# Attention output in one PSUM bank by four units, the projection a batch later, biases as rows of ones, in-place residual, loops written out

**Profiler page.** The page is one execution under the profiler, slowest core; times in us unless marked ns, Lnnn a source line. Parts: engine busy times, 40 slices in busy tenths (PEclk is TensorE's granted clock), DMA queues, the critical chain, the costliest instruction groups (busy, mean ns, idle before and its releaser), DMA issues.

```text
span 210.0 us, 4153 instructions
## 1 busy us (share of the span) xinstructions
PE 160.6 (76%) x1496; PEld 91.6 (44%) x1496; DVE 135.8 (65%) x317; ACT 107.3 (51%) x157; POOL 81.9 (39%) x104
## 2 busy tenths in 40 slices
PE   0730071687997987987997999878947999999983
PEld 0100031423443534544344445343414688878773
DVE  1269679729369588497596695694859396755302
ACT  2000004057997695886885987968960312323220
POOL 8005823736328047065064220350390756070000
PEclk9999999999999999999999999999995899999998
DMA  4876996000000000000000000000000000101101
GB/s 95 262 196 172 364 415 169 2 0 0 3 2 0 3 0 3 0 0 0 0 0 0 5 0 3 0 2 3 0 0 0 3 0 3 58 0 59 56 0 56
DMA packets 4559, 10.15 MB, mean 48 GB/s; under 512 B 826, under 2 KB 3090, under 8 KB 4432
## 3 DMA queue, kind: packets, MB, share of 16 engines
q1 hardware_dynamic: 4206, 9.89, 14.6%
q10 hardware_dynamic: 336, 0.05, 0.1%
HBM read 8.72 MB, written 1.22 MB: 47 GB/s over the span
## 4 chain that ended last, share of the span: by engine, by line
PE 41%; DVE 22%; issue 13%; ACT 9%; DMA 8%; POOL 4%; DVEq 1%; SPq 1%; ACTq 0%
PE ps_o L1196 10%; PE ps_s L1183 8%; PE ps_o L1073 6%; DMA xall<-in_x 5%; ACT pTs L541 4%; PE ps_x L999 4%; PE ps_x L1100 4%; PE ps_s L1058 3%; DVE qst L739 2%; DVE xT L700 2%; PE ps_x L1171 2%; POOL z2s L458 2%; DMA mbc<-mod_rows 2%; ACT sq L505 2%; DVE bst L641 2%
## 5 line engine op out<-in xcount | busy, mean ns | idle before, releaser
L541 ACT ACTIVATE pTs<-ps_s,escale 128x1024 f32<-128x1024 f32 x64 | 69.6, 1114 | 25.7 <-PE ps_s L1058 25.6
L1073 PE MATMUL ps_o<-pTs,v 128*32 128x256 f32 x512 | 41.4, 405 | 5.8 <-ACT pTs L541 5.6
L596 ACT ACTIVATE late<-ps_s 120x512 f32<-120x512 f32 (+1 forms) x20 | 11.9, 596 | 27.2 <-PE ps_s L1183 27.2
L383 POOL COPY v<-raw 128x288 f32<-128x288 f32 x8 | 4.5, 560 | 50.8 <-PE ps_o L1073 36.4
L1058 PE MATMUL ps_s<-qT,kT 32*128 32x256 f16 x256 | 23.4, 281 | 0.4 <-ACT pTs L541 0.4
L1196 PE MATMUL ps_o<-w_sb,late 120*128 120x144 f32 (+1 forms) x160 | 20.8, 287 | 0.7 <-ACT late L596 0.7
L1196 PEld LDWEIGHTS ps_o<-w_sb,late 120*128 120x128 f32 (+1 forms) x160 | 19.9, 190 | 1.2 <-ACT late L596 1.2
L1073 PEld LDWEIGHTS ps_o<-pTs,v 128*32 128x32 f32 x512 | 10.9, 110 | 20.2 <-issue 8.7
L1183 PE MATMUL ps_s<-late,w1s 110*120 110x512 f16 (+1 forms) x80 | 19.6, 399 | 0.0
L548 ACT ACTIVATE oT<-ps_o 128x256 f32<-128x256 f32 x32 | 12.3, 386 | 10.5 <-PE ps_o L1073 10.5
L705 DVE TENSOR_REDUCE ssum<-sq 128x64 f32<-128x576 f32 x8 | 6.0, 753 | 17.4 <-ACT sq L505 17.4
(11 more groups left out here) (110 smaller groups left out, 287.2 us busy)
## 6 DMA issues: line engine op xcount, KB each, us to landing
mbc<-mod_rows SPq DMA_DIRECT2D x8, 576.0 KB, 8.5
xall<-in_x SPq DMA_DIRECT2D x1, 1152.0 KB, 9.7
late<-in_w SPq DMA_DIRECT2D x1, 990.0 KB
out<-late SPq DMA_DIRECT2D x3, 288.0 KB, 2.2
z2s<-in_w_qkv SPq DMA_DIRECT2D x1, 742.5 KB
pTs<-in_w_mod SPq DMA_DIRECT2D x1, 486.0 KB
w_sb<-in_w SPq DMA_DIRECT2D x1, 337.5 KB
out<-late SPq DMA_DIRECT2D x2, 144.0 KB, 1.8
```

The source lines that it names most:

```text
L541: nc.scalar.activation(pT[u % NP].rearrange("p g n -> p (g n)"), ps_s[:, 2 * (u % 2):2 * (u % 2) + 2, :].rearrange("p a n -> p (a n)"), AC ...
L596: nc.scalar.activation(hT[k % 2][0:FW[f], f, :], ps_s[0:FW[f], (NF * k + f) % 4, :], ACT.Gelu_apprx_tanh, scale=UNSCALE).then_inc(gelued, 1)
L1073: mm = nc.tensor.matmul(ps_o[SLOT * g:SLOT * (g + 1), j % 2, 0:N], v[par][:, i, h, :], pT[u % NP][:, g, :], start=(i == 0), stop=(i == I - 1))
```

**Old kernel.**

| what | us |
|---|---|
| median of 3 runs | 212.95 |
| the profiled execution | 212.15 |
| its span, first to last instruction | 210.0 |
| TensorE busy in it | 160.6 |
| VectorE busy | 135.8 |
| ScalarE busy | 107.3 |
| GpSimd busy | 81.9 |

**Task.**

```python
mod = jax.nn.swish(c) @ w_mod + b_mod
sh_msa, sc_msa, g_msa, sh_mlp, sc_mlp, g_mlp = jnp.split(mod, 6, axis=1)
xn = _ln(x) * (1 + sc_msa[:, None, :]) + sh_msa[:, None, :]
qkv = xn @ w_qkv + b_qkv                       # then split into q, k, v by heads
q = _ln(q, g_q)
k = _ln(k, g_k)
attn = jax.nn.softmax(jnp.einsum('bhqd,bhkd->bhqk', q, k) * HD ** (-0.5), axis=-1)
o = jnp.einsum('bhqk,bhkd->bhqd', attn, v)
o = o.transpose(0, 2, 1, 3).reshape(B, N, H) @ w_proj + b_proj
x = x + g_msa[:, None, :] * o
xn2 = _ln(x) * (1 + sc_mlp[:, None, :]) + sh_mlp[:, None, :]
h = jax.nn.gelu(xn2 @ w1 + b1, approximate=True)
x = x + g_mlp[:, None, :] * (h @ w2 + b2)
```

**Modification.**

- `values` of four units go to one bank of `ps_o` (bank 1), units 0, 1 to its first half and 2, 3 to its second; ScalarE copies the whole bank, 128 x 512, twice per batch. Unit 0 or 4 waits for the copy of the four before. Bank 0 of `ps_o` becomes the place of the transposed x and of the projection.
- `project`, `projected` and `residual` of a batch run one iteration later (n-2 in iteration n). On TensorE `transpose_x` moves ahead and `make_qkv` to the end of the iteration, the waits for `xT_out` and kT go; on VectorE `stack` moves to the front, `channels` ahead of `split_q`, `xT_out` behind `q_out`.
- The biases `b_proj` and `b2` become a further row of the weights, against a row of ones in `o_ch` and `hT`; the rows GAB and GMB, `bias_in` and the addition of GMB go. `mbc` has six rows in place of eight.
- x1 is written into `xall` in place, its statistics straight into `bst`; `keep` and the copies go.
- `standardise` of the loop becomes two `tensor_scalar` (subtract, multiply) of 128 x 144.
- The hardware loops are written out.
- In batch 7 `early_roots` stands behind exponential 3, and `aggregate(early)` on VectorE behind `projected(5)`, `normalise(6)` and `residual(5)`.

The diff, cut to its core:

```diff
-MODS = 8
-A1, A2, B1, B2, GA, GM, GAB, GMB = range(MODS)
+MODS = 6
+A1, A2, B1, B2, GA, GM = range(MODS)
...
+        def proj_bank(n):
+
+            return ps_o[:, 0, :] if n < B - 2 else ps_x[:, 1, :]
...
-            sp.dma_start(wp_sb[:], w_proj).then_inc(ld_w, 16)
-
-            sp.wait_ge(set_dve.sem, set_dve.after(0, "mGB"))
+            sp.dma_start(wp_sb[0:HT], w_proj).then_inc(ld_w, 16)
+            sp.dma_start(wp_sb[HT:HT + 1, 0, :], b_proj.rearrange("(o c) -> o c", o=1)).then_inc(ld_w, 16)
+
+            sp.wait_ge(set_dve.sem, set_dve.after(0, "mG"))
...
+            sp.wait_ge(ld_w, 48)
+            sp.dma_start(w2_sb[FW[-1]:FW[-1] + 1, NF - 1, :], b2.rearrange("(o c) -> o c", o=1)).then_inc(b2_row, 16)
...
+                if S is prep:
+                    for i in range(I):
+                        t = b * I + i
+                        nc.gpsimd.tensor_scalar(z[:, i, :], xall[:, b, i * H:(i + 1) * H], mv[:, t, 0:1], rstd[:, t:t + 1],
+                                                ALU.subtract, ALU.mult).then_inc(S.pool.sem, 1)
+                    return
...
-            def bias_in(b):
-
-                nc.gpsimd.tensor_tensor(xb(b), xb(b), mb(b, GAB), ALU.add).then_inc(biased, 1)
...
-            def keep(n):
-
-                pool.wait_ge(post_dve.sem, post_dve.after(n, "x1"))
-                nc.gpsimd.tensor_copy(xb(n), x1[:]).then_inc(kept, 1)
...
-                xk = xall[:, 2 * k:2 * k + 2, :].rearrange("p b (i c) -> p b i c", i=I)
-                nc.gpsimd.tensor_tensor(xk, xk, m2(k, GMB), ALU.add).then_inc(res_pool, 1)
...
-            act.dma_start(bias2[:, 0, :], b_proj.rearrange("(o c) -> o c", o=1).broadcast_to([B, H])).then_inc(ld_b, 16)
-            act.dma_start(bias2[:, 1, :], b2.rearrange("(o c) -> o c", o=1).broadcast_to([B, H])).then_inc(ld_b, 16)
...
-            def output(n, j, par):
-
-                act.wait_ge(summed, n * U + (2 * j + 2))
-                nc.scalar.activation(oT[par][:, j, :], ps_o[:, j % 2, 0:N], ACT.Copy).then_inc(o_out, 1)
+            def output(n, pair, par):
+
+                act.wait_ge(summed, n * U + 4 * (pair + 1))
+                nc.scalar.activation(oT[par][:, 2 * pair:2 * pair + 2, :].rearrange("p j n -> p (j n)"), ps_o[:, 1, :],
+                                     ACT.Copy).then_inc(o_out, 1)
...
-                    output(n - 1, 3, 1 - par)
+                    output(n - 1, 1, 1 - par)
                 if makes:
                     roots(n + 1, prep)
                 exponentials(n, 1)
+                exponentials(n, 2)
+                exponentials(n, 3)
                 if not makes:
                     early_roots()
-                exponentials(n, 2)
+                exponentials(n, 4)
                 output(n, 0, par)
-                exponentials(n, 3)
-                exponentials(n, 4)
-                output(n, 1, par)
                 exponentials(n, 5)
                 exponentials(n, 6)
-                output(n, 2, par)
                 exponentials(n, 7)
...
+            nc.vector.memset(o_ch[64:HT + 1], 1.0).then_inc(o_ones, 1)
+            nc.vector.memset(hT[0][FW[-1]:FW[-1] + 1, NF - 1, :], 1.0).then_inc(h_ones, 1)
...
-            nc.vector.tensor_tensor(mrow[:, GAB:GAB + 2, :], m3[:, :, 2, :], bias2[:], ALU.mult).then_inc(D.sem, 1)
...
-                dve.wait_ge(biased, n + 1)
-                dve.wait_ge(kept, n)
-                nc.vector.tensor_tensor(x1[:], xb(n), xt[:], ALU.add).then_inc(post_dve.sem, 1)
-                dve.wait_ge(post_dve.sem, post_dve.after(n, "x1"))
+                nc.vector.tensor_tensor(xb(n), xb(n), xt[:], ALU.add).then_inc(res_dve.sem, 1)
+                dve.wait_ge(res_dve.sem, res_dve.after(n, "x1"))
                 for i in range(I):
-                    nc.vector.bn_stats(bst2[:, i, :], x1[:, i, :]).then_inc(post_dve.sem, 1)
-                dve.wait_ge(post_dve.sem, post_dve.after(n, "bn1"))
-                nc.vector.tensor_copy(bst[:, ds(n * I, I), :], bst2[:]).then_inc(post_dve.sem, 1)
+                    nc.vector.bn_stats(bst[:, n * I + i, :], xall[:, n, i * H:(i + 1) * H]).then_inc(res_dve.sem, 1)
 
             def iteration(n, par, first=False, makes=True, ahead=True):
 
+                if ahead and not first:
+                    stack(n + 2, prep)
                 if makes:
                     sums(n + 1, prep)
-                if ahead:
+                if ahead and first:
                     stack(n + 2, prep)
+                if n >= 2:
+                    projected(n - 2)
                 if makes:
                     norm_qk(n + 1, prep)
                 if not first:
                     normalise(n - 1)
                 if makes:
                     split_k(n + 1, prep)
-                if makes:
-                    split_q(n + 1, prep)
-                if ahead:
-                    xT_out(n + 2, prep)
                 if not first:
                     channels(n - 1)
                 if makes:
+                    split_q(n + 1, prep)
                     k_out(n + 1, prep, 1 - par)
                     q_out(n + 1, prep, 1 - par)
-                if not first:
-                    projected(n - 1)
-                    residual(n - 1)
-
+                if ahead:
+                    xT_out(n + 2, prep)
+                if n >= 2:
+                    residual(n - 2)
...
+            projected(B - 3)
+            normalise(B - 2)
+            residual(B - 3)
             aggregate(early)
-            normalise(B - 2)
...
+            nc.vector.memset(hT[1][FW[-1]:FW[-1] + 1, NF - 1, :], 1.0).then_inc(h_ones, 1)
...
-                if i == 0 and (is_later(n) or j >= 2):
-                    pe.wait_ge(o_out, n * JG + (j - 1))
+                if u % 4 == 0 and n * 2 + u // 4 > 0:
+                    pe.wait_ge(o_out, n * 2 + u // 4)
                 for g in range(4):
                     h = 8 * (j // 2) + 4 * (g % 2) + 2 * (j % 2) + g // 2
-                    mm = nc.tensor.matmul(ps_o[SLOT * g:SLOT * (g + 1), j % 2, 0:N], v[par][:, i, h, :],
+                    mm = nc.tensor.matmul(ps_o[SLOT * g:SLOT * (g + 1), 1, (j % 2) * N:(j % 2 + 1) * N], v[par][:, i, h, :],
                                           pT[u % NP][:, g, :], start=(i == 0), stop=(i == I - 1))
...
                 scores(n, 1, par)
-                values(n, 0, par)
+                if n >= 2:
+                    project(n - 2)
                 scores(n, 2, par)
                 if makes:
                     qkv_used(n + 1, prep)
                 if not first:
                     transpose_o(n - 1, 1 - par)
+                values(n, 0, par)
+                if ahead:
+                    if n >= 2:
+                        pe.wait_ge(gated, n - 1)
+                    transpose_x(n + 2, prep)
                 values(n, 1, par)
                 scores(n, 3, par)
                 values(n, 2, par)
+                scores(n, 4, par)
                 if not first:
                     transpose_o_tok(n - 1)
-                if ahead:
-                    transpose_x(n + 2, prep)
-                scores(n, 4, par)
                 values(n, 3, par)
                 scores(n, 5, par)
                 if makes:
-                    if ahead:
-                        pe.wait_ge(prep.x.sem, prep.x.after(n + 2, "xT"))
-                    else:
-                        pe.wait_ge(post_dve.sem, post_dve.after(n - 1, "o"))
                     transpose_k(n + 1, prep)
                 values(n, 4, par)
+                scores(n, 6, par)
                 if makes:
                     if not first:
                         pe.wait_ge(post_dve.sem, post_dve.after(n - 1, "och"))
                     transpose_q(n + 1, prep)
-                scores(n, 6, par)
-                if not first:
-                    if makes:
-                        pe.wait_ge(prep.dve.sem, prep.dve.after(n + 1, "kT"))
-                    project(n - 1)
                 values(n, 5, par)
                 scores(n, 7, par)
                 if makes:
                     scores(n + 1, 0, 1 - par)
+                values(n, 6, par)
                 if ahead:
-                    if not first:
-                        pe.wait_ge(gated, n)
                     pe.wait_ge(prep.dve.sem, prep.dve.after(n + 1, "qT"))
                     make_qkv(n + 2, prep)
-                values(n, 6, par)
...
             scores(n, 1, par)
-            pe.wait_ge(gated, n - 1)
+            project(n - 2)
             values(n, 0, par)
```

More of the change, by code:

```diff
@@ L426, in iteration @@
                     modulate(n + 3, prep)
-                    bias_in(n + 3)
-                if keeps:
-                    keep(n - 2)
-            iteration(0, 0, keeps=False)
+            iteration(0, 0)
             for b in range(4, B):
                 pool.wait_ge(mod_bc[b], 16)
-            iteration(1, 1, keeps=False)
-            with pool.Fori(1, 2) as it:
+            iteration(1, 1)
+            for it in range(1, 2):
```

(9 more changed lines are left out.)

67 lines of the change are left out of this document (31 added, 36 removed).

**After the run.** Change in run time: -4.5%.

The changed kernel takes 204.14 us (median of 4 runs, 203.3 to 205.73) against 214.0 for the kernel before in the same session: 0.955 of its time, with a 95% interval of 0.945 to 0.965. The forecast was 205.5, within 201 to 210. The profiled execution took 205.73 (span 203.9), the longest of the four. It is compared here with the profiled execution before (212.15, span 210.0).

A forecast was written before the change was run, and what follows sets the result against it. A ring of waits through VectorE's `xT_out` and TensorE's transposes of k bounds the loop. -5.4 - 2.3 - 1.0 - 1.0 + 2.2 = -7.5 takes 212.15 to 204.65; 0.80 for the median gives 205.5, range 201 to 210.

The forecast's parts named there:

- The loop: Batches 2 to 5: TensorE nearly full without the wait for `xT_out`, 13.1 us a batch, 5.4 us less in all.
- The start: Before batch 0: the split of q of batch 0 gets faster without `bias_in` beside it; 1.0 us less.
- the four tight places: Loop points without slack: `transpose_o` and values 4 behind output copies, next scores 0 behind q out, `make_qkv` behind `xT_out`; hence 13.1, not 12.8.
- The tail: Batch 7 and layer norm: `early_roots` waits for later statistics, `modulate2(0)` starts 3.3 us later, `stack2(0)`'s cast saves 1.1; +2.2 us.
- The split of q: VectorE in the loop: with GpSimd done before it, first operation 0.45 us instead of 0.92, second 0.5 instead of 0.97.
- the second rival: Split of q keeps its slow price, batches 2 to 5 take 14.0 us, total 209.1; chance 0.16.
- Batch 0: First batch: left as it is, 0 us, because its new order matches the old in all that waits there.
- Batch 1: No projection yet, but TensorE waits for the output copy at `transpose_o`: 12.5 us against 14.84, 2.3 less.
- Batch 6: No `transpose_x` or `make_qkv`; bounded by ScalarE and GpSimd's weights operation, 12.0 to 13.7; taken as 13.0 us, 1.0 less.
- the tail's clock: TensorE's wait for `stack2(0)` shrinks only from 4.5 to about 4.1 us, so the 0.50 clock behind it stays.
- The first rival: The clock stays up in the tail and 1.5 us come back, total 204.0; chance 0.16.
- The third rival: Values 0 and 4 wait for the single output bank's copy, 3.4 us longer a batch, total 226; chance 0.16.

The follow-up runs named there:

- the last two kernels: Changed kernel with `w1_h` and `w1s` made earlier: 200.54 us; the same plus 119 matmuls into a free bank: 195.39 us.
- the last kernel: Changed kernel with `w1_h` and `w1s` made earlier and 119 unread matmuls filling TensorE's waits: 195.39 us, 0.915 of the kernel before.
- the first repetition: The changed kernel again, no edit, in a further session: 203.39 us (span 201.6).
- the second repetition: The changed kernel again, no edit, in another further session: 205.44 us (median of 4), ratio 0.958 to the kernel before.

**Why the prediction came out as it did.**

**Right, and for its reasons.** The loop: 13.12 us against 13.1, TensorE without a gap, and the wait for `xT_out` gone; with that wait put back, all of the gain is lost. The start: 1.2 us less against 1.0, and the split of q of batch 0 went from 1.05 + 0.97 to 0.45 + 0.50 us as forecast. (The start of one and the same kernel differs by about 1 us between executions, so the total alone would not show it.) Of the four tight places the one that bit is the next scores 0 behind q out. The output copy takes 0.599 us (0.596 was taken). The tail by its steps: `modulate2(0)` starts 9.45 us behind the first exponential of batch 7 (9.3 forecast), ScalarE stands 0.73 us in front of `early_roots` (about 1), the collision with `w1s` stays (4.24 us), the cast takes 0.76 (0.9), the sum is +2.3 (+2.2).

**Right in size, wrong in the step.** The split of q was to fall to 0.45 and 0.5 us. The first did; the second stays at 0.98 in batches 2 to 4, because GpSimd's modulation still runs beside it. That was half of the second rival's condition, and yet nothing of its 14.0 us came. Batch 5 shows why: there the operation takes 0.50, and the batch is 13.12 all the same. With the first half fast, the second is no longer on the path; it ends at 81.91, and the transposes of q start at 82.07, behind scores 6. What both halves at the slow price would cost was not run. GpSimd's `tensor_scalar` of 128x144 was taken as 0.35 us, between 0.16 by scaling the one large row and 0.44, half of the row that it replaces; it takes 1.16 in the mean and 0.94 in the loop. So the standardisation got no cheaper: 1.88 us a pair in the loop against 0.88 + 0.76 = 1.64 for the two operations that it replaces. Nothing hung on it.

**Mis-sized terms.** Batch 0 was left at 0 and read +2.1 in the profile; -1.0 in another run of the same kernel. The term should have been a range of about 3 us, and the profile before already showed it: the units of values there change from 1.08 to 0.64 us inside batch 0. Batch 1 was forecast at 12.5 with a wait for the output copy that had no number; TensorE waits 1.20 us there and the batch takes 13.04. Batch 6 was forecast at 13.0 and takes 13.18; there `w1_h` on GpSimd holds the second operation of the split of k for 2.33 us, and TensorE waits 0.64.

**The step that failed: the tail's clock.** The text had TensorE wait about 4.1 us for the layer norm and the clock fall behind that, as before. TensorE waits 1.82 us there. The fall comes earlier, 9.9 us behind the first exponential of batch 7 instead of 13.4. It stands behind the 1.73 us in front of values 4, a wait which the text had named (values 4 queued behind the output copy, that behind `early_roots`) and put at no cost. The link from the wait to the fall is shown by the last two kernels, which differ there in nothing but the matmuls that fill it: without them the clock falls, with them it holds. TensorE's work from values 4 to the end of batch 7 takes 5.9 us, mostly at half pace, and 3.6 in the last kernel. That is where the other 2.3 of the 4.1 us went. In front of the transposes it costs nothing, because the layer norm's chain sets the end of that stretch.

**Luck: the rest, 1.3 us shorter.** Its length goes with the moment at which the clock comes back. In the profile above that is 3.2 us behind the start of the transposes, and the rest takes 49.8 us; in the first repetition 3.9 and 50.1; in the second 5.6 and 50.9; in the profile before 5.6 and 51.1. So where the clock came back as late as before, the same kernel kept about 0.2 of the 1.3 us, and no more than that is left for the work taken from GpSimd and VectorE. The first rival, a clock that stays up and gives back 1.5 us, did not come; the last kernel, where it does stay up, gained 1.0 by it.

**The third rival**, the bank exposed, was priced rightly in kind: with the copy one exponential later a batch costs 1.3 us more, about the 1.25 from which it would have decided. It did not come because the copy is ordered behind exponential 4 and not 5.

The median (204.14) lies under the forecast and the profile's own time (205.73) just above it. By the repetitions the spread between them is mostly batch 0. The sum is partly luck too: -6.1 us holds +2.1 in batch 0 and -1.3 in the rest, and all but about 0.2 of these is not the change's; without both it is -6.9 against the forecast -7.5.

**What to carry to other kernels.**

Find the wait behind which an engine's later work is queued in order, and move the work, not the operations' durations: with one copy and its wait put back in front, all of this loop's 5.3 us were lost, while the work taken from GpSimd was worth nothing there. (Whether that move alone, in the old kernel, would have brought them was not run.) Once an engine is full in the loop, look at the stages outside it, where a wait costs twice: here waits of TensorE of 1 to 2 us in the start and the tail also cost the pace of what followed, and filling them with matmuls nobody reads gave 5.0 us of span (198.7 to 193.7). Of these 2.6 lie in batch 0, whose length wanders without the filling. Do not scale the price of a small operation from a large one: 0.16 us by length was 0.94 to 1.16 on the chip.

**What the runs showed of the hardware.**

The granted clock fell from 1.00 to 0.50 in or shortly behind TensorE waits of 4.52 us, 1.73 us (batch 7) and 1.83 us (three of the four such waits in the kernel with the old wait; behind the fourth, in batch 3, it kept 1.00). It held 1.00 through waits of 1.31 us, 1.36, 1.24 and 1.27. The longest wait alone does not decide: in the second repetition it fell in batch 0 behind two waits of 0.99 and 0.93 us, 0.4 us of work apart. In the start of an execution the column read 1.00 while matmuls ran at half pace.

GpSimd and VectorE held each other up in either direction. Beside `w1_h` (2.39 us on GpSimd) VectorE's `tensor_tensor` of two SBUF inputs took 2.33 us instead of 0.46, while the cast before it took 0.52. Beside `w1s` (2.55 us on VectorE) GpSimd's addition took 4.24 instead of 1.41. The Trainium skill (SBUF — State Buffer, "SBUF: two separate sides") says that the two share ports under an exclusive lock, against VectorE's operations with two SBUF inputs too, and that whichever starts first keeps it for its whole instruction. The first case agrees with that. The second does not: GpSimd's operation started at 146.64 and `w1s` at 147.07, and `w1s` ran at its full pace (2.54 us in the profile before as at its new place) while the earlier one waited.
